# Position attention: input rows enter the projection's bank as an identity product, and a transfer that adds in memory makes the second sum

**Profiler page.** The page is one execution under the profiler, slowest core; times in us unless marked ns, Lnnn a source line. Parts: engine busy times, 40 slices in busy tenths (PEclk is TensorE's granted clock), DMA queues, the critical chain, the costliest instruction groups (busy, mean ns, idle before and its releaser), DMA issues. The chain is left out here.

```text
span 3403.3 us, 48188 instructions
## 1 busy us (share of the span) xinstructions
PE 2856.3 (84%) x17348; PEld 1885.1 (55%) x17348; DVE 2519.6 (74%) x4858; ACT 1355.5 (40%) x2077; POOL 1442.0 (42%) x1568
## 2 busy tenths in 40 slices
PE   5888888769999999999946777534899999999992
PEld 2445544424444444444414555423798999989992
DVE  4887888778888888888629999948666666666664
ACT  2454444236666666666633444210212121121223
POOL 0232333312332432343338787703455555555534
PEclk8998999879999999999977777655899999999996
DMA  2222232274454444554121222130333343333226
GB/s 84 99 99 99 99 110 101 87 167 71 88 102 77 94 98 70 102 95 76 35 66 55 69 81 75 51 90 32 70 71 57 58 72 68 61 57 71 47 33 212
DMA packets 205408, 276.66 MB, mean 81 GB/s; under 512 B 39441, under 2 KB 162834, under 8 KB 201746
## 3 DMA queue, kind: packets, MB, share of 16 engines
q1 hardware_dynamic: 174450, 230.96, 26.3%
q0 software_dynamic: 30720, 42.62, 8.1%
HBM read 164.11 MB, written 109.40 MB: 80 GB/s over the span
## 5 line engine op out<-in xcount | busy, mean ns | idle before, releaser
L1009 DVE TENSOR_REDUCE b_cmax<-b_ring 128x1 f32<-128x512 f32 (+3 forms) x1216 | 736.0, 657 | 133.5 <-PE b_ring L894 70.7
L989 ACT ACTIVATE b_pt<-b_s 128x1024 f32<-128x1024 f32 (+3 forms) x768 | 604.1, 811 | 359.0 <-PE b_s L937 279.5
L2205 ACT ACTIVATE e_hid<-e_h 128x512 f32<-128x512 f32 x320 | 191.7, 599 | 755.4 <-PE e_h L2163 721.0
L894 PE MATMUL b_ring<-b_aug_k,b_aug_q 108*128 108x512 bf16 (+3 forms) x1536 | 453.0, 332 | 14.6 <-DVE b_cmax L1009 12.2
L2122 POOL DMA_INDIRECT d_rows_all<-e_out,e_row x160 | 265.2, 1658 | 287.5 <-DVE e_out L2267 251.0
L937 PE MATMUL b_s<-b_aug_q,b_aug_k 111*128 111x512 bf16 (+3 forms) x1280 | 382.6, 317 | 1.2 <-ACT b_pt L989 0.9
L2177 PE MATMUL e_o<-e_w_high,e_hid_high 128*128 128x256 f32 x1280 | 362.4, 283 | 0.0
L2177 PE MATMUL e_o<-e_w_low,e_hid_high 128*128 128x256 f32 x1280 | 362.0, 283 | 0.0
L2177 PE MATMUL e_o<-e_w_high,e_hid_low 128*128 128x256 f32 x1280 | 359.1, 281 | 0.0
L1116 POOL TENSOR_SCALAR_AFFINE_SELECT b_pt<-b_pt 128x512 f32<-128x512 f32 x256 | 162.4, 635 | 446.2 <-ACT b_pt L989 446.2
L956 PE MATMUL b_av<-b_pt,b_v 128*32 128x512 f32 (+3 forms) x3072 | 327.3, 498 | 2.6 <-POOL b_pt L1116 2.6
(11 more groups left out here) (240 smaller groups left out, 5714.2 us busy)
## 6 DMA issues: line engine op xcount, KB each, us to landing
d_split<-a_parts SPq DMA_DIRECT2D x64, 384.0 KB, 2.6
b_aug_q<-d_split SPq DMA_DIRECT2D x192, 128.0 KB, 4.2
b_aug_k<-d_split SPq DMA_DIRECT2D x192, 128.0 KB, 6.9
d_v<-a_vs SPq DMA_DIRECT2D x8, 2048.0 KB, 6.3
b_v<-d_v SPq DMA_DIRECT2D x16, 1024.0 KB, 10.2
e_w_full<-in_w SPq DMA_DIRECT2D x16, 1024.0 KB, 5.7
a_xt<-in_xT SPq DMA_DIRECT2D x8, 1024.0 KB, 7.2
a_xs<-in_x SPq DMA_DIRECT2D x8, 1024.0 KB, 5.5
```

The costliest lines, as they stand in the source:

```text
L894: mm = pe.matmul(own, q[0:SCORE_ROWS, hd, t * P:t * P + P], k[0:SCORE_ROWS, hd, 512 * kc:512 * kc + n_keys], start=n_keys > P, stop=not di ...
L989: act.activation(pt[:, k % 3, 2 * pair:2 * pair + 2, 0:n], s_bank[pair][:, :, 0:n], ACT.Exp).then_inc(exp_done.sem, 1)
L1009: dve.tensor_reduce(cmax[:, g, h0:h0 + heads, t, kc], by_head, AX.X, ALU.max).then_inc(ring_read.sem, 1)
L2205: act.activation(hid[:, n % HID, :], h_bank[n % H_BANKS][:, :], ACT.Gelu).then_inc(gelu_done.sem, 1)
```

**Starting point.**

| what | value |
|---|---|
| time, median of three | 3400.24 us |
| profiled execution | 3405.21 us, span 3403.3 us, granted TensorE clock 0.901 |
| position attention | about 1739 to 2240 us of the span |
| busy from 2000 to 2055 us | VectorE 52.69, GpSimd 44.66, TensorE 41.18, ScalarE 23.61 us |
| granted TensorE clock in that stretch | 0.75 |
| one 128x512 matmul of L1400 | 616 ns |
| one 128x512 ScalarE copy of a bank (L1515) | 601 ns |
| transfers that SyncE issues for 1024 KB here | 4.6 to 10.4 us to landing |

**Computes.**

```python
# x: [8, 1024, 256], the third layer's output
def _forward(x):                            # _L1_ffn_ref
    qkv = _ln(x, ln1_weight, ln1_bias) @ qkv_weight.T        # 8 groups of 2 queries, 1 key, 1 value, 16 wide
    attn = softmax(causal(q @ k / 4))                        # over the 8 sequences, per position
    attn_out = attn @ v
    hidden = x + attn_out @ proj_weight.T                    # first sum
    probs = softmax(_ln(hidden, ln2_weight, ln2_bias) @ router_weight)
    moe = top-2 of 8 experts, gelu FFN of 256 -> 1024 -> 256, capacity 2560 rows
    return hidden + moe
out = _layernorm(x + _forward(x))            # so x + hidden = x + (x + attn_out @ proj_weight.T) is stored for later
```

**Modification.** TensorE now multiplies `x_back` by the identity into the projection's bank before the projection is summed on top. ScalarE copies the bank to `ha`. VectorE's two additions are gone. `x3` now lies in `rows_all` itself, and GpSimd issues a transfer that adds `ha` to it in memory, after the front's statistics in its list. VectorE's second moments stand earlier in its list. Hunks that only rename or remove signals are left out.

```diff
@@ -1181,19 +1181,18 @@
     ORDER = {
-        "vector": (("front", 0), ("scores", 0), ("add", 0), ("scores", 1), ("add", 1), ("scores", 2), ("add", 2),
-            ("scores", 3), ("add", 3), ("less_max", 0), ("scores", 4), ("scores", 5), ("moments", 0), ("scores", 6),
-            ("probabilities", 0), ("scores", 7), ("less_max", 1), ("values", 0), ("values", 1), ("values", 2),
-            ("probabilities", 1), ("values", 3), ("last_products", 0), ("values", 4), ("values", 5), ("values", 6),
-            ("values", 7)),
+        "vector": (("front", 0), ("scores", 0), ("scores", 1), ("scores", 2), ("moments", 0), ("scores", 3),
+            ("less_max", 0), ("scores", 4), ("scores", 5), ("scores", 6), ("probabilities", 0), ("scores", 7),
+            ("less_max", 1), ("values", 0), ("values", 1), ("values", 2), ("probabilities", 1), ("values", 3),
+            ("last_products", 0), ("values", 4), ("values", 5), ("values", 6), ("values", 7)),
         "scalar": (("front", 0), ("copies", 0), ("exponentials", 0), ("copies", 1), ("copies", 2),
             ("exponentials", 1), ("tail", 0), ("copies", 3), ("turned", 0)),
-        "pool": (("products", 0), ("products", 1), ("products", 2), ("front", 0), ("products", 3), ("products", 4),
+        "pool": (("products", 0), ("products", 1), ("products", 2), ("front", 0), ("sum", 0), ("products", 3), ("products", 4),
             ("products", 5), ("products", 6), ("products", 7), ("tail", 0), ("products", 8), ("products", 9),
             ("products", 10), ("products", 11), ("products", 12), ("products", 13), ("products", 14)),
         "tensor": (("front", 0), ("tail", 0), ("project", 0)),
     }
-    OF_NEXT, OF_LAST = ("front", "copies"), ("tail", "add", "moments")
+    OF_NEXT, OF_LAST = ("front", "copies"), ("tail", "sum", "moments")
     BUFS = 3
     assert UNITS % BUFS == 0
     with ExitStack() as ctx:
...
@@ -1326,10 +1323,6 @@
                 sp.dma_start(x_front[:], at_positions(x3, 0)).then_inc(xf_in.sem, 16)
                 sp.dma_start(x_back[:], at_positions(x3, 0)).then_inc(xb_in.sem, 16)
                 load_front(1)
-
-            def store_sum(j):
-                sp.wait_ge(rr_done.sem, rr_done.at(j))
-                sp.dma_start(at_positions(resid, j), rr[:]).then_inc(rr_out.sem, 16)
             def store_tail(j):
                 sp.wait_ge(n2_done.sem, n2_done.at(j, NP2 - 1))
...
@@ -1340,7 +1333,7 @@
             def turn(j, parity, has_tail, has_front):
                 if has_tail:
-                    store_sum(j - 1)
+                    sp.wait_ge(p_ready.sem, p_ready.at(j - 1, NP2 - 1))
                     sp.dma_start(x_back[:], at_positions(x3, j)).then_inc(xb_in.sem, 16)
                 if has_front and j != NT - 2:
                     load_front(j + 2)
...
@@ -1376,6 +1368,8 @@
                 for p in range(NP2 + 1):
                     if p < NP2:
+                        if before:
+                            before(p)
                         source_wait(j, ready, p)
                         turn_pair(p)
                     if p:
...
@@ -1417,19 +1411,25 @@
                 turned(lambda s, k: n2[:, s, k * P:k * P + P], t3_ready, t3_copied, j, products)
             def turn(j, parity, has_tail, has_front):
+                def residual(p):
+
+                    if p == 0:
+                        pe.wait_ge(xb_in.sem, xb_in.at(j))
+                    pe.wait_ge(p_read.sem, p_read.at(j, p - 2))
+                    pe.matmul(p_bank[p % 2][:, :], eye[:, :],
+                              x_back[:, 2 * p:2 * p + 2, :].rearrange("p t d -> p (t d)"), start=True, stop=False)
+
                 def products(p):
-
-                    pe.wait_ge(p_read.sem, p_read.at(j, p - 2))
                     for s in (2 * p, 2 * p + 1):
                         for k in range(DC):
                             mm = pe.matmul(p_bank[p % 2][:, (s % 2) * D:(s % 2) * D + D],
                                            aot[:, p % 2, k, (s % 2) * P:(s % 2) * P + P], wp[:, k, :],
-                                           start=(k == 0), stop=(k == DC - 1))
+                                           start=False, stop=(k == DC - 1 and s % 2 == 1))
                     mm.then_inc(p_ready.sem, 1)
                 def project(_):
                     turned(lambda s, k: ao[:, s].rearrange("p g r d -> p (g r d)")[:, k * P:k * P + P], t2_ready,
-                           t2_copied, j, products)
+                           t2_copied, j, products, residual)
                 in_order("tensor", {"front": lambda _: front(j + 1, 1 - parity), "tail": lambda _: tail(j - 1),
                                     "project": project}, has_tail, has_front)
...
@@ -1508,12 +1508,22 @@
                     exp_done.sem, 1)
             def turn(j, parity, has_tail, has_front):
+                def copy_sum(p):
+                    if p == 0 and j:
+                        act.wait_ge(sum_out.sem, sum_out.at(j - 1))
+                    act.wait_ge(p_ready.sem, p_ready.at(j, p))
+                    act.activation(ha[:, 2 * p:2 * p + 2, :].rearrange("p t d -> p (t d)"), p_bank[p % 2][:, :],
+                                   ACT.Copy).then_inc(p_read.sem, 1)
+
                 def turned(_):
                     for p in range(NP2):
                         act.wait_ge(t2_ready.sem, t2_ready.at(j, p))
                         act.wait_ge(p_ready.sem, p_ready.at(j, p - 2))
                         act.activation(aot[:, p % 2].rearrange("p c t -> p (c t)"), t_bank[p % 2][:, :],
                                        ACT.Copy).then_inc(t2_copied.sem, 1)
+                        if p:
+                            copy_sum(p - 1)
+                    copy_sum(NP2 - 1)
                 in_order("scalar", {"front": lambda _: norm_front(j + 1), "tail": lambda _: tail(j - 1),
                                     "copies": lambda p: front_pairs(j + 1, 1 - parity, (p,)),
...
@@ -1590,21 +1599,6 @@
                 else:
                     ins.then_inc(ao_done.sem, 1)
-            def add_residual(j, p):
-                hp = slice(2 * p, 2 * p + 2)
-                if p == 0:
-                    dve.wait_ge(xb_in.sem, xb_in.at(j))
-
-                    dve.wait_ge(n2_done.sem, n2_done.at(j, -1))
-                    dve.wait_ge(rr_out.sem, rr_out.at(j, -1))
-                dve.wait_ge(p_ready.sem, p_ready.at(j, p))
-                dve.tensor_tensor(ha[:, hp, :], p_bank[p % 2][:, :].rearrange("p (t d) -> p t d", t=2),
-                                  x_back[:, hp, :], ALU.add).then_inc(p_read.sem, 1)
-                dve.drain()
-                ins = dve.tensor_tensor(rr[:, hp, :], ha[:, hp, :], x_back[:, hp, :], ALU.add)
-                if p == NP2 - 1:
-                    ins.then_inc(rr_done.sem, 1)
-
             def turn(j, parity, has_tail, has_front):
                 def last_products(_):
                     dve.drain()
...
@@ -1616,16 +1610,13 @@
                                     "less_max": lambda group: less_max(j, group),
                                     "probabilities": lambda group: probabilities(j, group),
                                     "values": lambda s: sum_values(j, parity, s), "last_products": last_products,
-                                    "add": lambda p: add_residual(j - 1, p),
                                     "moments": lambda _: second_moments(j - 1)}, has_tail, has_front)
             def second_moments(j):
-                dve.drain()
+                dve.wait_ge(p_read.sem, p_read.at(j, NP2 - 1))
                 moments(1, ha)
             def tail(j):
-                for p in range(NP2):
-                    add_residual(j, p)
                 second_moments(j)
             turns(dve, turn, front, tail)
...
@@ -1647,6 +1638,10 @@
                 pool.wait_ge(pool_step[which].sem, pool_step[which].at(j, 1))
                 pool.tensor_tensor(shift[:, which, :], minus_mean[:, which, :], rstd[:, which, :], ALU.mult).then_inc(
                     shift_done[which].sem, 1)
+
+            def add_sum(j):
+                pool.wait_ge(p_read.sem, p_read.at(j, NP2 - 1))
+                pool.dma_start(at_positions(x3, j), ha[:], accum_op=ALU.add).then_inc(sum_out.sem, 16)
             def products(j, parity, u):
                 s = u % N
...
@@ -1662,9 +1657,13 @@
             def turn(j, parity, has_tail, has_front):
                 in_order("pool", {"front": lambda _: inverse_std(j + 1, 0), "tail": lambda _: inverse_std(j - 1, 1),
-                                  "products": lambda u: products(j, parity, u)}, has_tail, has_front)
-
-            turns(pool, turn, lambda j, parity: inverse_std(j, 0), lambda j: inverse_std(j, 1))
+                                  "sum": lambda _: add_sum(j - 1), "products": lambda u: products(j, parity, u)}, has_tail, has_front)
+
+            def tail(j):
+                add_sum(j)
+                inverse_std(j, 1)
+
```

(25 more changed lines are left out.)

**After the run.** Change in run time: +0.59%.

The changed kernel takes 3423.19 us, the median of four runs (3421.93 to 3423.95), against 3401.24 us for the kernel before beside it. The ratio is 1.0059 (95% interval 1.0047 to 1.0072): it is slower, by about 22 us. Its profiled execution has a span of 3421.9 us at a granted clock of 0.905.

A forecast was written before the change was run, and what follows sets the result against it. Position attention was taken as bound by VectorE and GpSimd passing buffers in turns. 16 us from removed additions less 7 x 2.2 us of transfer issue left about 1 us gained: 3399 us, range 3390 to 3422.

The forecast's parts named there:

- The removal is worth some 16 us: Position attention: taking eight additions a turn off VectorE gains 2.5 to 2.8 us in each of six full turns.
- GpSimd's issue costs 2.2 us a turn: Ahead of GpSimd's product block: issuing the new transfer takes about 2.2 us, paid seven times; called the weakest term.
- Turn 7 and the tail come out even: End of position attention: nearly no net change, as GpSimd must wait there for ScalarE's copy of the sum.
- The transfer costs its issue time on GpSimd and nothing else: Position attention turns: only the issue, 2.2 us, is charged; the transfer has most of a turn to land.
- The identity products and ScalarE's copies fall into idle time: TensorE and ScalarE: four products and four copies a turn, about 0.6 us each, are hidden in slack.
- The other side: GpSimd's issue grows with rows to 5 or 6 us, kernel about 3422 us; slower by over 0.2% given 0.34.

**Why the prediction was wrong.**

The forecast was a gain of about 1 us, from 16 us of VectorE additions taken away and 15 us for GpSimd's issue of the new transfer. The kernel became 22 us slower. The main cause is a stall that the sum did not hold: behind the transfer from GpSimd, VectorE's next instruction with two SBUF inputs, the first group's subtraction, waited until GpSimd had run out of products. It took about 8.75 us in each of turns 1 to 7, instead of 1.19 to 1.44 in the kernel before. With two short breaks put into GpSimd's run and nothing else changed, it took 1.23 us and the kernel 3405.40 us instead of 3423.19. So the stall is worth about 18 us, and 20 or more if what the breaks themselves cost (2 to 4 us, from one run) is added. A tiny computation in the transfer's place left the subtraction at 1.24 us, and a plain transfer there gave 8.77 us at the same phase. Without the stall the forecast would have been close: with the breaks the changed kernel was 3.8 us slower than the kernel before beside it (3405.40 against 3401.61).

- **The removal is worth some 16 us, 2.5 to 2.8 in each full turn: the total held, its place did not.** With the second sum's transfer taken off GpSimd (SyncE stores plainly, the addition in memory left out), the kernel took 3388.47 us beside 3403.78, 15.3 us less. A full turn fell from 55.3 to 53.1 us, by a little over 2, and the last stretch, which holds turn 7 and the tail, from 131.2 to 124.1.
- **GpSimd's issue costs 2.2 us a turn, 15 in all: the total was near, what it is made of was not.** GpSimd's next product started 1.25 us after the issue in turn 1 and about 1.04 us after it in turns 2 to 7. But the transfer also waits there for ScalarE's copies of the sum, up to 1.44 us in the full turns and 9.39 us in turn 7. With breaks in both kernels, the one with the transfer took 14.9 us more than the one without (3405.40 against 3390.49, one run).
- **Turn 7 and the tail come out even: not in the changed kernel, and mostly because of the stall.** From GpSimd's last instruction of the front's statistics to the next stage's first fill the changed kernel took 139.5 us instead of 131.2. With the transfer in the same place and two breaks in GpSimd's run it took 132.3, so the stall made 7.2 of the 8.3 us. The wait that the forecast named was there: GpSimd stood idle for 9.39 us ahead of the transfer in turn 7, where the kernel before waited 2.27 us ahead of the same products. The 7.1 us that the removal gains in this stretch nearly pay for it.
- **The transfer costs its issue time on GpSimd and nothing else: this step failed, and it carries the miss.** VectorE lost 8.75 - 1.23 = 7.5 us a turn to it, and 18 / 7 = 2.6 us a turn came through. What came through includes GpSimd's wait of 1.77 us ahead of product 7, which needs a buffer that VectorE frees.
- **The identity products and ScalarE's copies fall into idle time: in part.** The copies took 597 ns each, as forecast. The forecast had four identity products a turn of about 0.6 us; the trace shows eight records a turn, 848 ns each on average and 48.4 us over the eight turns. Since GpSimd waited for the copies of the sum, this work was not all hidden; what it cost by itself no run shows.
- **The other side, a transfer whose issue takes 5 or 6 us and a kernel of 3422 us: the time was met for another reason.** The issue took 1.66 us, and that 3422 lies next to the measured 3423.19 is luck.

From run to run, each against the kernel before beside it: -15.3 us with the additions gone and SyncE storing, +3.8 with the transfer from GpSimd and two breaks, +22.0 with the transfer and no breaks. So the transfer's slot, its waits and the breaks make 19.1 us, and the stall the other 18.2. These parts add up to the measured time because they are differences between the same runs; that they do is no further evidence.

The Trainium skill, SBUF — State Buffer, section "Who interferes with whom", says that a VectorE instruction with two SBUF inputs contends with a GpSimd instruction that reads SBUF. Its section "Summary: rules for kernel authors" says that of two such instructions the second one to issue is fully blocked until the first finishes. The trace of before agrees: in turn 1 the subtraction ended 0.28 us after the one product instruction that was in flight when it began, and over the turns it took 1.19 to 1.44 us. Behind a GpSimd transfer the measurement differs: the subtraction was passed over at four further starts of product instructions (1836.36, 1838.11, 1839.87 and 1841.88), took 8.75 us and ended 0.30 us after the last of them had ended; the measurement decides.

**What to carry to other kernels.**

Before a transfer moves to GpSimd, look at what GpSimd runs next: if that is an unbroken run of SBUF computations, VectorE's next instruction with two SBUF inputs may wait for the end of the run. Issue the transfer where GpSimd soon falls idle, or break the run. Moved behind the second statistics, the same work took 3397.26 us, 6.5 us less than the kernel before beside it (ratio 0.9983, 0.9973 to 0.9993). Two breaks of 0.08 us, each a wait of GpSimd for its own last product, took the changed kernel from 3423.19 to 3405.40 us. A wait put into an in-order engine's list must also be checked in the last turn, where the work that used to hide it is missing: GpSimd's wait for the copied sum was at most 1.44 us in a full turn and 9.39 us in turn 7.

**What the runs showed of the hardware.**

- A 128x256 subtraction on VectorE took 8.75 us behind a transfer from GpSimd and ended 0.30 us after GpSimd's run of eight product instructions did. With two breaks in that run it took 1.23 us and ended 0.29 us after the instruction ahead of the first break; a break of 0.08 us was enough. With no transfer ahead of the run it ended 0.28 us after the instruction in flight.
- VectorE's instructions with one SBUF input were not held: behind the transfer, amid the same products, the statistics took 412 ns (411 before) and the 128x256 maximum 0.60 us, in both kernels.
- A plain transfer of 1,024 rows of 1 KB showed 1.01 us on GpSimd, and the adding one 1.66 us, but the next product started 1.23 us after the plain one and 1.25 us after the adding one in turn 1. The adding one landed 10.1 us after its issue (median; 8.8 to 11.3).
- Why a GpSimd transfer changes who is let in, and why turns 2 to 7 escaped when it was issued later and turn 1 did not, was not settled. The traces show only that in turns 1 to 7 of the changed kernel it lasted until GpSimd's first pause, and that without the transfer no subtraction was held beyond the instruction in flight.
